# Norms joined and applied by ScalarE, dt summed by GpSimd, and GpSimd's product with C in two instructions

### What does this kernel compute?

```python
def mamba(x):                                   # once forward, once on the reversed sequence
    u, z = split(x @ in_w.T)                    # 256 channels each
    u = silu(causal_conv4(u) + conv_b)
    x_dbl = u @ xproj_w.T                       # 8 + 16 + 16
    dt = softplus(x_dbl[..., :8] @ dt_w.T + dt_b)
    dA, dBu = exp(dt[..., None] * A), dt[..., None] * Bm[:, :, None, :] * u[..., None]
    h = dA_t * h + dBu_t                        # scan over time, 16 states a channel
    y = sum_n(h * C) + u * D
    return (y * silu(z)) @ out_w.T

xn = layernorm(x) * gamma + beta
x1 = layernorm(x + (x + mamba_f(xn) + mamba_b(xn)))
out = layernorm(x1 + moe_top2(x1))
```

### What was edited?

The input's norm moves from steps 17 to 20 to steps 59 to 63, and its small instructions are joined with those of the output's norm (of another sequence) in one set over twice as many columns. All three norms are applied by ScalarE, as scale and shift, in eight activations of 128x128, where VectorE subtracted and multiplied. The Newton step on the root loses a small instruction, and one makes the shift. The maximum with 0 in softplus goes into ScalarE's evacuation (Relu for Identity), and the sum that is left goes from VectorE to GpSimd, in the step where it was. GpSimd's product with C becomes two instructions of 128x512.

```diff
-NEXT_NORM = {17: ("stats", 0), 18: ("spread", 0), 20: ("normal", 0)}
-ROUTE = {6: ("stats", 1), 7: ("spread", 1), 8: ("normal", 1), 12: ("best", 0), 13: ("comb", 0)}
-ROUTE_TILES = {9: [("x1T", 0), ("x1T", 1)], 11: [("logits", 0)], 13: [("rank", 0)]}
-OUT_NORM = {58: ("combine", 0), 59: ("stats", 2), 60: ("spread", 2), 62: ("normal", 2)}
+ROUTE = {12: ("best", 0), 13: ("comb", 0)}
+ROUTE_TILES = {10: [("x1T", 0), ("x1T", 1)], 11: [("logits", 0)], 13: [("rank", 0)]}
+OUT_COMBINE = 58
+NORMS = {
+    6: [("stats", -1, 1)], 7: [("spread", -1, "mid")], 8: [("root", -1, "mid"), ("newton", -1, "mid")], 9: [("apply", -1, 1)],
+    59: [("stats", 2, 0), ("stats", -2, 2)], 60: [("spread", 0, "ends")], 61: [("root", 0, "ends")],
+    62: [("newton", 0, "ends")], 63: [("apply", -2, 2)], 2: [("apply", 1, 0)],
+}
...
+    if local == SUM:
+        events.append(("dt_sum", *following))
     if local == ODD:
         events.append(("odd", *following))
     events += [("scan", 0, k, 0), ("scan", 0, k, 1)] + takes
-    if local == SUM:
-        events.append(("dt_sum", *following))
...
+            def normal(b, q, which):
+
+                act.wait_ge(newton_ready, NORM_NO[b - (which == 0), "mid" if which == 1 else "ends"] + 1)
+                x1q = x1[:, q % 2]
+                src, dst, done = ((xn[:], xn[:], xn_ready), (res[:], x1q, x1_ready), (x1q, x1q, rows_ready))[which]
+                g, first = ((1, 0), (0, 0), (1, BLK))[which]
+                if which == 1 and q > 1:
+                    act.wait_ge(stored, 16 * q)
+                for i in range(BLK):
+                    ins = act.activation(dst[:, i, :], src[:, i, :], ACT.Identity,
+                                         bias=shift[g][:, first + i:first + i + 1],
+                                         scale=rstd[g][:, first + i:first + i + 1])
+                ins.then_inc(done, 1)
...
-                    act.activation(pre[:, i, :], bank, ACT.Identity, bias=dt_b[:, d, i:i + 1])
+                    act.activation(pre[:, i, :], bank, ACT.Relu, bias=dt_b[:, d, i:i + 1])
...
-                pool.tensor_tensor(state[:, k % 4], state[:, k % 4],
-                                   rows_bc[:, row(q, k), 1:2, :].to_broadcast([P, NH, CH]),
-                                   ALU.mult).then_inc(product_ready, 1)
+                for h in range(NH):
+                    ins = pool.tensor_tensor(state[:, k % 4, h, :], state[:, k % 4, h, :], rows_bc[:, row(q, k), 1, :],
+                                             ALU.mult)
+                ins.then_inc(product_ready, 1)
+
+            def sum_dt(q, s):
+
+                pool.wait_ge(soft_ready, q * NSEG + s + 1)
+                pool.tensor_tensor(dt[:, s % 2], pre[:], dt[:, s % 2], ALU.add).then_inc(dt_ready, 1)
...
-                for i in range(BLK):
-                    ins = dve.tensor_scalar(dst[:, i, :], src[:, i, :], mean[:, i:i + 1], rstd[:, i:i + 1],
-                                            ALU.subtract, ALU.mult)
-                ins.then_inc(done, 1)
+                st, v, apt = stats[g][:, at], var[g][:, at], apart[g][:, at]
+                dve.tensor_tensor(mean[g][:, at], st[:, :, 1], st[:, :, 4], ALU.add)
+                dve.tensor_tensor(apt, st[:, :, 1], st[:, :, 4], ALU.subtract)
+                link(dve.tensor_tensor(v, st[:, :, 2], st[:, :, 5], ALU.add))
+                dve.tensor_scalar(v, v, 1.0 / D, EPS, ALU.mult, ALU.add)
+                link(dve.scalar_tensor_tensor(apt, apt, 0.25, apt, ALU.mult, ALU.mult))
+                dve.tensor_tensor(v, v, apt, ALU.add).then_inc(var_ready, 1)
+
+            def newton_step(b, group):
+
+                dve.wait_ge(root_ready, NORM_NO[b, group] + 1)
+                g, at = live(b, group)
+                n, r = newton[g][:, at], rstd[g][:, at]
+                link(dve.tensor_tensor(n, var[g][:, at], r, ALU.mult))
+                link(dve.scalar_tensor_tensor(n, n, -0.5, r, ALU.mult, ALU.mult))
+                link(dve.scalar_tensor_tensor(r, n, 1.5, r, ALU.add, ALU.mult))
+                dve.scalar_tensor_tensor(shift[g][:, at], mean[g][:, at], -0.5, r, ALU.mult, ALU.mult).then_inc(
+                    newton_ready, 1)
...
-            def times_u(q, s):
-
-                dve.wait_ge(soft_ready, q * NSEG + s + 1)
-                dve.scalar_tensor_tensor(dt[:, s % 2], pre[:], 0.0, dt[:, s % 2], ALU.max,
-                                         ALU.add).then_inc(dt_ready, 1)
```

More of the change, by code:

```diff
@@ L49 @@
 GATE, SESSION, ROWS_OUT, SOFT, SUM, SKIP, ODD = 1, 7, 10, 12, 13, 13, 14
-NEXT_NORM = {17: ("stats", 0), 18: ("spread", 0), 20: ("normal", 0)}
 NEXT_TURN = {29: 0, 30: 1, 45: 2, 46: 3}
-ROUTE = {6: ("stats", 1), 7: ("spread", 1), 8: ("normal", 1), 12: ("best", 0), 13: ("comb", 0)}
-ROUTE_TILES = {9: [("x1T", 0), ("x1T", 1)], 11: [("logits", 0)], 13: [("rank", 0)]}
-OUT_NORM = {58: ("combine", 0), 59: ("stats", 2), 60: ("spread", 2), 62: ("normal", 2)}
+ROUTE = {12: ("best", 0), 13: ("comb", 0)}
[6 more added lines that the diff above has]
+}
 SCATTER = {15 + i: i for i in range(2 * BLK)}
 GATHER = {41 + i: i for i in range(2 * BLK)}
-SP_EVENTS = {63: ("store", -2), 12: ("res_load", 0), 52: ("xn_load", 2)}
+SP_EVENTS = {1: ("store", -3), 12: ("res_load", 0), 52: ("xn_load", 2)}
 UNIT_STARTS = (37, 42, 47, 53, 58, 63, 69, 74, 79, 85, 90, 95)
@@ L131, in slot_events @@
         events.append(("uc0", *following))
[L132 to L137, removed]
+    if ROUTE.get(k - 1, ("",))[0] == "best":
+        decays.insert(1, ("ratio", -1))
+    decays[1:1] = [e for e in NORMS.get(k, []) if e[0] == "root"]
     events += decays
@@ L161, in slot_events @@
         events.append(("rows_store", *following))
-    for table, off in ((NEXT_NORM, 1), (ROUTE, -1), (OUT_NORM, -2)):
-        if k in table:
-            events.append((table[k][0], off, table[k][1]))
+    if k in ROUTE:
+        events.append((ROUTE[k][0], -1, ROUTE[k][1]))
+    if k == OUT_COMBINE:
+        events.append(("combine", -2))
+    events += [e for e in NORMS.get(k, []) if e[0] != "root"]
     if k in SP_EVENTS:
@@ L172, with ends_of, active @@
 ITERATION = [e for k in range(STEPS) for e in slot_events(k)]
+def ends_of(b):
+    return [which for which, off in ((0, 2), (2, -2)) if 0 <= b + off < B]
+def active(b, e):
+    return bool(ends_of(b)) if e[-1] == "ends" else 0 <= b + e[1] < B
 def events_of(b):
-    return [e for e in ITERATION if 0 <= b + e[1] < B]
+    return [e for e in ITERATION if active(b, e)]
 def iterations(do):
-    for b in range(-1, B + 2):
+    for b in range(-2, B + 4):
         do(b)
@@ L187 @@
 NORM_NO = {}
-for b in range(-1, B + 2):
+STATS_NO = {}
+for b in range(-2, B + 4):
     for e in events_of(b):
@@ L191 @@
             TILE_NO[b, e] = len(TILE_NO)
+        elif e[0] == "stats":
+            STATS_NO[b + e[1], e[2]] = len(STATS_NO)
         elif e[0] == "spread":
-            NORM_NO[b + e[1], e[2]] = len(NORM_NO)
+            NORM_NO[b, e[2]] = len(NORM_NO)
 TILE_AT = {(e[0], b + e[1], e[2]): n for (b, e), n in TILE_NO.items() if e[0] in ("fold", "g", "h")}
@@ L253, in build @@
         res = sb("res", [P, BLK, D])
[L254 to L259, removed]
+        stats = [sb(f"stats_{i}", [P, n * BLK, 6]) for i, n in enumerate((1, 2))]
+        mean = [sb(f"mean_{i}", [P, n * BLK]) for i, n in enumerate((1, 2))]
+        apart = [sb(f"apart_{i}", [P, n * BLK]) for i, n in enumerate((1, 2))]
+        rstd = [sb(f"rstd_{i}", [P, n * BLK]) for i, n in enumerate((1, 2))]
+        var = [sb(f"var_{i}", [P, n * BLK]) for i, n in enumerate((1, 2))]
+        newton = [sb(f"newton_{i}", [P, n * BLK]) for i, n in enumerate((1, 2))]
+        shift = [sb(f"shift_{i}", [P, n * BLK]) for i, n in enumerate((1, 2))]
         xnT = sb("xnT", [P, 2, TAPS - 1 + L])
@@ L329, in build @@
         scratch_ready, chain = sem("scratch_ready"), sem("chain")
+        newton_ready = sem("newton_ready")
         scratch_free = [sem(f"scratch_free_{i}") for i in range(BANKS)]
@@ L479, in _ @@
                         sp.dma_start(res[:], x_rows[b]).then_inc(res_loaded, 16)
-                    elif name == "xn_load":
+                    elif name == "xn_load" and b > -2:
                         tile_wait(sp, b, ("xnT", 1, 0, 2 * NC - 1))
@@ L676, in odd_decay, with live, root @@
                                scale=a_neg[:, s // NC, 1, n:n + 1]).then_inc(decay1_ready, 1)
-            def root(q, which):
-                nth = NORM_NO[q, which]
+            def live(b, group):
+                if group == "mid":
+                    return 0, slice(0, BLK)
+                ends = ends_of(b)
+                return 1, slice(0 if 0 in ends else BLK, 2 * BLK if 2 in ends else BLK)
+            def root(b, group):
+                nth = NORM_NO[b, group]
+                g, at = live(b, group)
                 act.wait_ge(var_ready, nth + 1)
-                act.activation(rstd[:], var[:], ACT.Ln).then_inc(log_ready, 1)
```

(43 more changed lines are left out.)

### What does the profiler show before the change?

How to read it: one execution, slowest core, us unless ns; L and a number is a source line. 1 busy time by engine, 2 the same in 40 slices (tenths; PEclk the granted TensorE clock), 3 DMA queues, 4 the chain that set the end, 5 groups by cost and what they waited for, 6 DMA issues and landing times. The chain is left out here.

```text
span 2813.7 us, 40080 instructions
## 1 busy us (share of the span) xinstructions
PE 2220.0 (79%) x12650; PEld 1569.0 (56%) x12650; DVE 2243.2 (80%) x3157; ACT 1619.0 (58%) x2396; POOL 2143.5 (76%) x1327
## 2 busy tenths in 40 slices
PE   4677666988788888879788887888888888878884
PEld 2444344665555556656566555665565556556663
DVE  3999997889888997898987998889987997884122
ACT  3555544765665656756566555665566656644442
POOL 2889879986898779976899768987799769982202
PEclk8989977998999988998899989999899989988887
DMA  5334334765465555665565644656466555654552
GB/s 151 134 124 148 135 104 142 229 202 169 155 213 191 187 163 174 192 195 162 166 196 190 199 158 157 223 176 199 148 195 200 169 181 169 208 173 126 171 159 68
DMA packets 325635, 478.32 MB, mean 170 GB/s; under 512 B 32024, under 2 KB 207408, under 8 KB 325424
## 3 DMA queue, kind: packets, MB, share of 16 engines
q1 hardware_dynamic: 317232, 458.97, 50.8%
q0 software_dynamic: 8192, 16.79, 1.9%
HBM read 445.82 MB, written 29.83 MB: 169 GB/s over the span
## 5 line engine op out<-in xcount | busy, mean ns | idle before, releaser
L849 POOL TENSOR_TENSOR state<-state,rows_bc 128x1024 f32<-128x1024 f32 x512 | 1204.8, 2353 | 60.8 <-DVE last L990 55.6
L838 POOL TENSOR_TENSOR drive<-dtu,rows_bc 128x512 f32<-128x512 f32 x512 | 658.1, 1285 | 296.9 <-DVE state L980 288.8
L517 PE MATMUL y_acc<-ident,state 128*128 128x128 f32 x4096 | 596.7, 293 | 326.2 <-POOL state L849 325.7
L517 PEld LDWEIGHTS y_acc<-ident,state 128*128 128x128 f32 x4096 | 508.1, 151 | 498.8 <-POOL state L849 443.4
L675 ACT ACTIVATE decay<-dt,a_neg 128x512 f32<-128x512 f32 x512 | 353.6, 691 | 626.7 <-DVE state L980 625.8
L980 DVE TENSOR_TENSOR_SCAN state<-decay,last,drive 128x512 f32<-128x512 f32 x512 | 633.3, 1271 | 95.7 <-ACT decay L675 30.4
L980 DVE TENSOR_TENSOR_SCAN state<-decay,drive 128x512 f32<-128x512 f32 x512 | 601.6, 1211 | 59.4 <-ACT decay L675 37.0
L629 PE MATMUL scratch<-xsT,w 128*128 128x128 f32 x2944 | 479.2, 312 | 0.0
L629 PEld LDWEIGHTS scratch<-xsT,w 128*128 128x128 f32 x2944 | 403.8, 213 | 118.9 <-issue 118.9
L666 ACT ACTIVATE decay<-dt,a_neg 128x512 f32<-128x512 f32 x512 | 363.0, 710 | 32.8 <-DVE dt L995 32.3
L969 DVE TENSOR_TENSOR drive<-dtu,rows_bc 128x512 f32<-128x512 f32 x512 | 349.0, 682 | 2.9
(11 more groups left out here) (137 smaller groups left out, 2402.7 us busy)
## 6 DMA issues: line engine op xcount, KB each, us to landing
rows_bc<-bc_rows SPq DMA_DIRECT2D x512, 512.0 KB, 3.8
w<-in_W SPq DMA_DIRECT2D x552, 256.0 KB
xs<-x_sorted SPq DMA_DIRECT2D x184, 64.0 KB
y_sorted<-ys SPq DMA_DIRECT2D x88, 128.0 KB, 3.9
xn<-in_x SPq DMA_DIRECT2D x8, 512.0 KB, 5.9
res<-in_x SPq DMA_DIRECT2D x8, 512.0 KB, 5.7
out<-x SPq DMA_DIRECT2D x8, 512.0 KB, 3.3
x_sorted<-y_back SPq DMA_DIRECT2D x2, 1472.0 KB, 9.2
```

What stands on the lines that cost most here:

```text
L517: mm = pe.matmul(y_acc[:, i, h * P:(h + 1) * P], state[:, k % 4, h, i * P:(i + 1) * P], ident[:], start=False, stop=(n == N - 1), is_trans ...
L838: pool.tensor_tensor(drive1[:, k % 2, :], dtu1[:, s % 2, :], rows_bc[:, row(q, k), 0, :], ALU.mult).then_inc(drive1_ready, 1)
L849: pool.tensor_tensor(state[:, k % 4], state[:, k % 4], rows_bc[:, row(q, k), 1:2, :].to_broadcast([P, NH, CH]), ALU.mult).then_inc(product ...
```

### How long did it take before?

| | before |
|---|---|
| median of 3 runs | 2809.24 us (2797.3 to 2819.53) |
| the profiled execution | 2815.38 us, span 2813.7 us |
| PE busy | 2220.0 us (79%) |
| DVE (VectorE) busy | 2243.2 us (80%) |
| ACT (ScalarE) busy | 1619.0 us (58%) |
| POOL (GpSimd) busy | 2143.5 us (76%) |
| POOL, product with C, 128x1024, 512 times | 1204.8 us, 2353 ns each |
| POOL, drive, 128x512, 512 times | 658.1 us, 1285 ns each |
| POOL idle before the drive, nearly all for VectorE's scan | 296.9 us |
| ACT idle before the second decay, for VectorE's scan | 626.7 us |

### What was expected?

GpSimd was taken to bound the scatter and gather stretches, VectorE those around the norms and routing. Gains of 129 us less 82 lost and 20 for ScalarE made some 25 us faster, 2785 us, range 2725 to 2855 us.

### Did it help?

Change in run time: +0.9%.

The changed kernel takes 2834.32 us (median of 4 runs, 2828.89 to 2838.72), the kernel before 2807.31 us beside it: ratio 1.009, 95% interval 1.0051 to 1.0129. It is slower by 27 us; forecast were 25 us less than before. The time lies within the range given, the direction was wrong.

What follows compares the result with a forecast made beforehand.

Steps and rivals of the forecast that it cites:

- the direction: Whole kernel: some 25 us faster; chance of faster by over 1% 0.44, within 1% 0.30, slower by over 1% 0.26.
- The norms: On VectorE, 35 us gained from applications and 30 us from joining input's and output's norms; ScalarE's bursts charged 20 us.
- The product in two instructions: On GpSimd, two halves need 2.46 us against 2.31, 0.15 us more in about 300 of 512 steps: 45 us lost.
- VectorE's waits for GpSimd getting shorter: On VectorE's small instructions: shorter GpSimd instructions should shorten their waits, 15 us gained.
- The dt sum: 16 of 32 sums counted on each engine: 16 x 2.31, 37 us lost on GpSimd; at 3.05 us, 49 gained on VectorE.
- The way to the other side: GpSimd's load grows by 75 + 77 us and bounds nearly all steps; VectorE's relief becomes waiting: about 2850 us.

### Why was the prediction wrong?

Forecast were 2785 us, 25 us faster; measured are 2834.3 us, 27 us slower than 2807.3.

The main cause of the loss: the change gives GpSimd, which sets the pace in 44 of the 64 steps of a sequence, 75 us more in its product by making it two instructions, and 75 us of dt sum. Each of the two makes the kernel slower by itself, by 34 us (2843.2 us) and by 35 us (2843.8 us). The norms by themselves make it faster by 37.5 us (2771.4 us against 2808.9). 34 + 35 - 37.5 is 32; the whole change measured 27. Against the forecast of each part, the split came out 4 us worse (30 us lost after the shorter waits), the norms 7.5 us worse (45 gained), and the dt sum 47 us worse (12 gained). The last is the error that turned the sign.

Point by point:

- **The product in two instructions, forecast as 45 us lost: right.** In every step in which GpSimd is full (its length read from the start of one of GpSimd's drives to the next) the split alone costs 0.12 to 0.15 us, as the start-to-start times of one product (2.31 us) and of a half (1.23 us) said. There are 44 such steps in a sequence where some 37 were counted, so they cost 6.0 us a sequence, 48 us in all. The Trainium skill, page "GPSIMD Engine Reference", section "Elementwise — side-by-side cycle accounting", names a dispatch over two hops in software for each GpSimd instruction and gives no time for it; that two halves take longer than one product agrees with it.
- **VectorE's waits for GpSimd getting shorter, forecast as 15 us gained: about right in time.** With the split alone the kernel lost 34 us and not 48. A small instruction of VectorE that took 2.11 us before, ending with GpSimd's product, took 1.03 us with the split and ended with the first half; its step fell from 8.66 to 7.13 us. Outside the full steps some 13 us came back, leaving out a sequence that the clock disturbed. VectorE's busy time did not fall (2251.0 us against 2243.2): other instructions waited longer, so its busy time is not where such a gain can be read.
- **The norms, forecast as 35 + 30 us gained less 20 us: right.** That is 45 us gained, and 37.5 were measured with the norms changed alone. The two steps of the old input norm fell by 1.6 and 3.4 us a sequence, the step in which x1's norm was applied by 2.1 us, and the routing's steps 12 to 15 grew by 2.3 us.
- **The dt sum, forecast as 37 us lost on GpSimd and 49 us gained on VectorE, 12 us the better: this is the step that failed.** Measured by itself it costs 35 us, with the norms changed 15 us, with norms and split changed 36 us. The loss on GpSimd was of the right kind: in the two full steps of a sequence 1.5 us each, 24 us for the eight sequences where 37 were forecast. The gain of 49 us did not show: outside those two steps the sum's move lost 11 us more. Its size had been taken from a mean, although the forecast read the 1.6 us mean of the 128x8 sum beside it as mostly waiting.
  - The mean of 3.05 us, from which the gain was computed, is mostly waiting. The line's own spread before was 1198 ns at the least, 2891 ns at the median, 6779 ns at the most. Where GpSimd was idle it took 1.2 us; in a step in which GpSimd was full it took 4.97 us and ended 1.1 us after GpSimd's product. The Trainium skill, page "SBUF — State Buffer", section "SBUF: two separate sides", says that GpSimd and a VectorE instruction with two inputs in SBUF hold one pair of ports, one of them at a time and for a whole instruction; 4.97 us for an instruction that elsewhere takes 1.2 agree.
  - Where VectorE sets the pace, in steps 13 and 61, the dt sum stands between the softplus and the first decay of the next segment, and GpSimd's 2.36 us take the place of VectorE's 1.2 us. Step 61 grew from 6.8 to 8.5 us in every kernel with the dt sum on GpSimd, and fell to 6.75 us when the sum was cut to 64 columns; with the dt sum moved alone, 1.2 of the 1.7 us came back in the next two steps. Around step 13 nothing was lost where TensorE's clock was as before: steps 12 to 15 took 29.3 us at a granted clock of 0.85 in one sequence, against 29.1 to 29.5 at 0.86 before.
  - But that clock was lower in most sequences. Steps 12 to 15 took up to 35.3 us, on average 2.9 us more than before, some 23 us of the run. With the dt sum moved alone the granted clock was 0.878 to 0.886 over each of four executions, in the kernel before beside them 0.891 to 0.898 over each of seven. So this part of the loss came with the move, and the forecast had no term for it; by what way the move brings the lower clock is not shown. The other steps gave some 10 us back.
- **The way to the other side, VectorE's relief turning almost wholly into waiting for GpSimd (2850 us), came true in part.** The waits of VectorE's scans for GpSimd's drive went from 36.9 to 167.2 us while its busy time fell by 182. The relief by the norms was not lost: it was worth 37.5 us and kept the time below 2850.

That the dt sum's time and not its wait in GpSimd's order costs is shown by the changed kernel with the sum cut to 64 of 1,024 columns: the wait for the softplus stayed and the time was 2781.4 us, 53 us less than as changed, 33 of it in the two full steps.

What stays open is the share of each: with the norms changed the split costs 27 us and the dt sum 15 us, but both together 63. Of the 3.3 us a sequence by which the split costs more with the dt sum moved, 2.7 lie in steps 12 to 15, where the clock was low in four of the last six sequences of the changed kernel.

### What carries over to other kernels?

Before moving work off an engine, read the least time of the instruction and not its mean: where the mean is two to three times the least, as here (3.05 and 1.2 us), most of it can be waiting, and the move frees little more than the least time. Ask of each step which engine sets its pace, and charge the move there at the new engine's own duration; GpSimd, busy 76% on average, was at 96% in a stretch of the gather and set the pace in 44 of 64 steps. Cutting an elementwise instruction on GpSimd in halves cost 0.14 us in every step that GpSimd paced, 48 us here; that VectorE's small instructions got in after the first half gave some 13 us back. It can pay only where such waits, or work that can start on the first half, are the larger part.

### What did the runs show that was not expected?

TensorE's clock goes with the length of one step. In step 13 VectorE and ScalarE wait for the router's logits. In the changed kernel the step took 17.4 us in four of the last six sequences and 14.4 in the other two; with the product in one instruction 14.4 us in all six. The timelines of TensorE at the logits, first of the changed kernel, then of the changed kernel with the product in one instruction:

```profile
1326.27 3.58 PE L611 MATMUL scratch<-wg,x1T 128*128 128x8 f32 x16
...
1330.32 2.08 PE L647 MATMUL scratch<-xsT,w 128*128 128x128 f32 x8
```
```profile
1302.08 1.95 PE L611 MATMUL scratch<-wg,x1T 128*128 128x8 f32 x16
...
1304.28 1.82 PE L647 MATMUL scratch<-xsT,w 128*128 128x128 f32 x8
```

The same sixteen small matmuls take 3.58 us at 1.2 GHz and 1.95 us at 2.4 GHz. Over steps 9 to 14 the granted clock was 0.74 to 0.75 in the sequences with the long step, 0.87 in those with the short one, 0.82 and 0.86 in the other kernel. The clock was low in the steps before the logits in both kernels; it came back before the logits in one and after them in the other. In both TensorE had waited for ScalarE's application of the norm (3.43 us with one product, 3.30 as changed), and the eight matmuls of 128x128 after the wait took 2.08 us where those before it had taken 1.16; the wait does not tell the two apart. Four such steps of 3 us are 12 us of the profiled run, and they explain some of the 21 us by which the split costs more with the dt sum moved (48 us against 27). The dt sum moved alone shows the same: step 13 took 17.4 us in three of six sequences, 14.3 in two and 12.8 in one, while the kernel before had one slow sequence in six (11.5 us against 8.7 to 9.2). What decides which sequences fall to the low clock was not tried.

ScalarE's application of a norm took 480 ns for 128x128 from SBUF to SBUF, where VectorE's took 342 to 356 ns on average; it was still a gain, since ScalarE had the time. GpSimd's indirect DMA took 1.81 us beside VectorE's dt sum and 1.01 us in the same step with the dt sum on GpSimd.
